# Decoder layer: context loads of the cross-attention issued together in slot 0 of a batch, statistics and variances in earlier slots, and a last stage with wider and fewer VectorE operations

## The edit

In the cross-attention SyncE issues the three loads of a batch's context (256 KB each) ahead of slot 0 of a period, where before one was issued behind the bias rows of each of the slots 0, 1 and 2. VectorE's statistics move from slots 5, 6, 7, 9, 10, 11 to slots 3, 3, 5, 6, 7, 9, and the variances from slot 11 to slot 9.

In the last stage the heads are normalised two tiles at a time over eight PSUM banks instead of one tile over two; GpSimd blends the last four of sixteen tiles; the running sum over tiles takes four shifted additions instead of fifteen; the block of a slot comes from rounding instead of a reduction; one of the two index products goes to GpSimd; the found indices take four operations instead of eight (tokens are stored twice, so that one index serves gather and scatter); the rows that are complete before the last expert are turned and copied before that expert's result; and GpSimd adds the residual to the second choice's rows for the last three of four groups, instead of a VectorE addition.

```diff
             def period(i, p):
                 if isinstance(i, int) and p == -1:
                     first_rows()
+                if live(i, p + 4) and (not isinstance(i, int) or p + 4 >= 2):
+                    for r in range(NB):
+                        next_context(i, p + 4, r)
                 for c in range(NC):
                     if live(i, p) and (c + QC < NC or live(i, p + 2)):
                         sp.wait_ge(s_made, NC * seq(i, p) + c + 1)
@@ -929,8 +933,6 @@
                         stack_keys(i, p + 1, c // 2 - 1)
                     if c == 8 and live(i, p + 1):
                         negated_maxima(i, p + 1)
-                    if c < NB and live(i, p + 4) and (not isinstance(i, int) or p + 4 >= 2):
-                        next_context(i, p + 4, c)
                     if c == 7 and live(i, p + 2):
                         next_queries(i, p + 2)
...
-            STATS_AT = (5, 6, 7, 9, 10, 11)
+            STATS_AT = (3, 3, 5, 6, 7, 9)
 
             def period(i, p):
                 for c in range(NC):
@@ -1152,9 +1154,10 @@
                         dve.tensor_reduce(mx1[:], mx[:], AX.X, ALU.max).then_inc(g_max, 1)
                     if c == 6 and live(i, p + 1):
                         negate(i, p + 1)
-                    if c in STATS_AT and later(i, p + 4):
-                        statistics(i, p + 4, 2 * STATS_AT.index(c))
-                    if c == 11 and later(i, p + 4):
+                    for t in range(NC // 2):
+                        if STATS_AT[t] == c and later(i, p + 4):
+                            statistics(i, p + 4, 2 * t)
+                    if c == 9 and later(i, p + 4):
                         variance(dve, start, seq(i, p + 4))
...
+            last = slice(NT - 4, NT)
+            pool.wait_ge(less_made, 1)
+            pool.tensor_tensor(x1[:, last, :], x1[:, last, :], x1[:, last, :], ALU.add).then_inc(less_made, 1)
+            pool.wait_ge(less_made, 2)
+            pool.wait_ge(sig_out, 1)
+            pool.tensor_tensor(gated[:, last, :], gated[:, last, :], x2[:, last, :], ALU.mult).then_inc(less_made, 1)
+            pool.wait_ge(less_made, 3)
+            pool.tensor_tensor(gated[:, last, :], gated[:, last, :], x1[:, last, :], ALU.add).then_inc(less_made, 1)
 
             pool.wait_ge(index_made, 1)
-            pool.wait_ge(kept, 64)
+            pool.tensor_tensor(parts[:, :, 0:NQ], inside, strided(C("high")[0:TP], [[1, TOPK * NT], [0, NQ]]),
...
+            for n in range(1, 4):
+                part = picked[:, 1, 4 * n:4 * n + 4, :]
+                pool.wait_ge(second_weighted, 4 * (n + 1))
+                pool.tensor_tensor(part, part, x2[:, 4 * n:4 * n + 4, :], ALU.add).then_inc(less_made, 1)
...
-                if t >= 2:
-                    pe.wait_ge(att_out, t - 1)
+                if t >= 8 and t % 2 == 0:
+                    pe.wait_ge(att_out, t - 6)
                 for l in range(2 * VH):
                     at = 128 * l - VW * (l % 2)
-                    mm = pe.transpose(psum[0:TP, t % 2, at:at + 128], o[:, t, l, :], ident)
-                mm.then_inc(oT_made, 1)
+                    mm = pe.transpose(psum[0:TP, t % 8, at:at + 128], o[:, t, l, :], ident)
+                if t % 2:
+                    mm.then_inc(oT_made, 1)
+            pe.wait_ge(att_out, NT)
...
-                if e >= 1:
+                if e >= 1 and e < E:
                     outcome(e - 1)
-
-                whole = e - 1 if e < E else E
-                if e == E:
-                    pe.wait_ge(z_out, E)
-                elif whole > 0:
-                    pe.wait_ge(z_out, whole)
-                while whole > 0 and turned < NQ and (turned + 2) * TP <= whole * CAP:
-                    n = turned // 2
-                    if n >= 2:
-                        pe.wait_ge(zT_out, n - 1)
-                    for j in range(2):
-                        mm = pe.transpose(psum[0:TP, 6 + n % 2, j * D:(j + 1) * D],
-                                          obT[:, (turned + j) * TP:(turned + j + 1) * TP], ident)
-                    mm.then_inc(zT_made, 1)
-                    turned += 2
+                for whole in ((e - 1,) if e < E else (E - 1, E)):
+                    if whole == E:
+                        outcome(E - 1)
+                    if whole > 0:
+                        pe.wait_ge(z_out, whole)
+                    while whole > 0 and turned < NQ and (turned + 2) * TP <= whole * CAP:
+                        n = turned // 2
+                        if n >= 2:
+                            pe.wait_ge(zT_out, n - 1)
+                        for j in range(2):
+                            mm = pe.transpose(psum[0:TP, 6 + n % 2, j * D:(j + 1) * D],
+                                              obT[:, (turned + j) * TP:(turned + j + 1) * TP], ident)
+                        mm.then_inc(zT_made, 1)
+                        turned += 2
...
-            for t in range(NT):
-                dve.wait_ge(oT_made, t + 1)
-
-                p = psum[0:TP, t % 2, :]
-                own.link(dve.reciprocal(strided(rden[:, t % 2, :], [[4, 4], [1, 4]]),
-                                        strided(p, [[32, 4], [128, 4]], HD)))
-                dve.tensor_tensor(strided(att[:, t, :], [[4 * HD, 4], [HD, 4], [1, HD]]),
-                                  strided(p, [[32, 4], [128, 4], [1, HD]]),
-                                  strided(rden[:, t % 2, :], [[4, 4], [1, 4], [0, HD]]), ALU.mult)\
-                   .then_inc(att_out, 1)
+            for g in range(NT // 2):
+                dve.wait_ge(oT_made, g + 1)
+                p, over = psum[0:TP, 2 * (g % 4), :], rden[:, g % 2, :]
+                own.link(dve.reciprocal(strided(over, [[8, 4], [1, 8]]), strided(p, [[32, 4], [128, 8]], HD)))
+                dve.tensor_tensor(strided(att[:, 2 * g, :], [[HD, 4], [4 * HD, 8], [1, HD]]),
+                                  strided(p, [[32, 4], [128, 8], [1, HD]]),
+                                  strided(over, [[8, 4], [1, 8], [0, HD]]), ALU.mult).then_inc(att_out, 2)
...
-            own.link(dve.tensor_tensor(gated[:], gated[:], x2[:], ALU.mult))
-            own.link(dve.scalar_tensor_tensor(out=gated[:], in0=x1[:], scalar=2.0, in1=gated[:],
-                                              op0=ALU.mult, op1=ALU.add))
+            most = slice(0, NT - 4)
+            own.link(dve.tensor_tensor(gated[:, most, :], gated[:, most, :], x2[:, most, :], ALU.mult))
+            own.link(dve.scalar_tensor_tensor(out=gated[:, most, :], in0=x1[:, most, :], scalar=2.0,
+                                              in1=gated[:, most, :], op0=ALU.mult, op1=ALU.add))
+            dve.wait_ge(less_made, 4)
...
-            own.link(dve.memset(rt[:, 3, 0, :], 0.0))
-            own.link(dve.tensor_copy(rt[:, 4, :, :], psum[0:TP, 2, 0:NT * E].rearrange("p (t e) -> p t e", e=E)))
-            for t in range(1, NT):
-                own.link(dve.tensor_tensor(rt[:, 3, t, :], rt[:, 3, t - 1, :], rt[:, 4, t - 1, :], ALU.add))
+            own.link(dve.tensor_copy(run[:, 0, 9:8 + NT, :],
+                                     psum[0:TP, 2, 0:(NT - 1) * E].rearrange("p (t e) -> p t e", e=E)))
+            for n in range(4):
+                of = run[:, n % 2]
+                own.link(dve.tensor_tensor(run[:, 1 - n % 2, 8:, :], of[:, 8:, :], of[:, 8 - 2 ** n:8 + NT - 2 ** n, :],
+                                           ALU.add))
             own.link(dve.tensor_tensor(rt[:, 4, :, :], psum[0:TP, 1, 0:NT * E].rearrange("p (t e) -> p t e", e=E),
-                                       rt[:, 3, :, :], ALU.add))
+                                       run[:, 0, 8:, :], ALU.add))
...
+            own.link(dve.tensor_scalar(block_of[:], slot, 1.0 / TP, 0.5 - 0.5 / TP, ALU.mult, ALU.subtract))
+            own.link(dve.tensor_scalar(block_of[:], block_of[:], WHOLE, None, ALU.add))
+            own.link(dve.tensor_scalar(block_of[:], block_of[:], WHOLE, None, ALU.subtract))
+            own.link(dve.scalar_tensor_tensor(out=within[:], in0=block_of[:], scalar=-float(TP), in1=slot,
+                                              op0=ALU.mult, op1=ALU.add))
             own.link(dve.tensor_tensor(reached, strided(slot, [[1, Q], [0, NQ + 1]]),
                                        strided(C("edge")[0:TP], [[0, Q], [1, NQ + 1]]), ALU.is_ge))
-            own.mark(dve.tensor_reduce(block_of[:], reached[:, :, 1:NQ], AX.X, ALU.add))
-            own.link(dve.tensor_tensor(inside, reached[:, :, 0:NQ], reached[:, :, 1:NQ + 1], ALU.subtract))
-            own.mark(dve.scalar_tensor_tensor(out=within[:], in0=block_of[:], scalar=-float(TP), in1=slot,
-                                              op0=ALU.mult, op1=ALU.add))
-            for m, name in enumerate(("high", "low")):
-                own.mark(dve.tensor_tensor(parts[:, :, m * NQ:(m + 1) * NQ], inside,
-                                           strided(C(name)[0:TP], [[1, Q], [0, NQ]]), ALU.mult))
-            own.settle()
```

(66 more changed lines are left out.)

## What the kernel has to compute

```python
x = layernorm(x + self_attention(x))               # 16 heads, 4 KV heads, causal window 64
# cross attention: q from LN(x), k and v from LN(ctx), rope on q and k, a bias by position
a = softmax(q @ k.T * SCALE + bias) @ v            # 16 heads of 8, 56 queries, 1500 keys a batch
a = a @ Wout.T + b_out
g = sigmoid(a @ Wgate.T + b_gate)
x = layernorm(x + (g * a + (1 - g) * x))
# experts: top 2 of 8, capacity 280 each
gates = softmax(x @ w_router + b_router); topv, topi = top_k(gates, 2)
pos = cumsum(onehot(topi)) - 1; keep = pos < 280   # place of a token in its expert's buffer
out = gelu(buf @ w1 + b1) @ w2 + b2                # buf: the kept tokens, gathered by expert
y = sum over the two choices of weight * out[expert, pos], over the sum of the weights
x = layernorm(x + y)
```

## Baseline

| what | before |
|---|---|
| median of 3 runs | 1131.09 us (1130.22 to 1131.32) |
| profiled execution: its time, its span | 1126.94 us, 1125.1 us |
| TensorE busy (matmul) | 946.4 us, 84% |
| VectorE, ScalarE, GpSimd busy | 806.8 us, 758.0 us, 762.6 us |
| mean granted TensorE clock | 0.924 of full speed |
| one period in the middle of the trace | 25.4 us |

### One profiled run, no edit

How to read it: one execution, slowest core, us unless ns; L and a number is a source line. 1 busy time by engine, 2 the same in 40 slices (tenths; PEclk the granted TensorE clock), 3 DMA queues, 4 the chain that set the end, 5 groups by cost and what they waited for, 6 DMA issues and landing times. The chain is left out here.

```text
span 1125.1 us, 32197 instructions
## 1 busy us (share of the span) xinstructions
PE 946.4 (84%) x11036; PEld 701.2 (62%) x11036; DVE 806.8 (72%) x1930; ACT 758.0 (67%) x1269; POOL 762.6 (68%) x674
## 2 busy tenths in 40 slices
PE   6985579999999999999999999999999998653670
PEld 4544246677777777677777777777777776553450
DVE  6654588888888888888888888888888772376124
ACT  5643347878888887878888888778888866230324
POOL 6632488888887888888887788888888772010660
PEclk9986589999999999999999999999999999875795
DMA  7101546667676666676766666666766555641114
GB/s 225 57 17 36 115 115 164 176 175 191 171 182 168 177 163 174 160 188 173 183 177 169 181 162 170 164 185 170 187 175 173 141 148 145 210 162 34 37 40 104
DMA packets 82856, 167.22 MB, mean 149 GB/s; under 512 B 25418, under 2 KB 46570, under 8 KB 82296
## 3 DMA queue, kind: packets, MB, share of 16 engines
q1 hardware_dynamic: 80952, 163.36, 55.4%
q0 software_dynamic: 1280, 2.30, 0.7%
q10 hardware_dynamic: 576, 0.92, 0.2%
HBM read 80.58 MB, written 11.86 MB: 82 GB/s over the span
## 5 line engine op out<-in xcount | busy, mean ns | idle before, releaser
L1117 DVE TENSOR_REDUCE b_mx<-psum 128x1 f32<-128x500 f32 x672 | 427.6, 671 | 139.5 <-PE psum L1022 134.9
L1077 ACT ACTIVATE b_prob<-psum 125x896 f32<-125x896 f32 x384 | 352.5, 919 | 110.8 <-PE psum L972 109.0
L1022 PE MATMUL psum<-b_khi,b_qmax 128*128 128x500 f32 x672 | 239.7, 414 | 39.3 <-DVE b_mx L1117 37.0
L972 PE MATMUL psum<-b_qstack,b_stack 123*125 123x224 f32 x1536 | 260.9, 292 | 6.8 <-ACT b_prob L1077 2.5
L972 PEld LDWEIGHTS psum<-b_qstack,b_stack 123*125 123x125 f32 x1536 | 199.4, 188 | 45.8 <-issue 33.6
L955 PEld LDWEIGHTS psum<-b_prob,cross_vx 125*32 125x32 f32 x6144 | 140.5, 109 | 86.7 <-issue 79.8
L1184 POOL TENSOR_TENSOR b_kt<-b_kt,tab 128x500 f32<-128x500 f32 x96 | 120.4, 1254 | 105.9 <-DVE b_kt L1125 105.8
L955 PE MATMUL psum<-b_prob,cross_vx 125*32 125x112 f32 x6144 | 187.6, 262 | 1.5 <-ACT b_o L1060 0.9
L202 ACT ACTIVATE xin<-xin,ctx_shift,ctx_rstd 125x128 f32<-125x128 f32 x384 | 170.7, 489 | 24.5 <-POOL ctx_shift L194 24.5
L1177 POOL TENSOR_TENSOR b_qstack<-b_qs,ct 96x896 fp32r<-96x896 f32 x96 | 159.9, 1680 | 0.0
L1022 PEld LDWEIGHTS psum<-b_khi,b_qmax 128*128 128x128 f32 x672 | 113.1, 194 | 61.7 <-DVE b_mx L1117 55.3
(11 more groups left out here) (201 smaller groups left out, 990.7 us busy)
## 6 DMA issues: line engine op xcount, KB each, us to landing
b_stack<-b_khi SPq DMA_DIRECT2D x256, 187.5 KB, 3.2
b_qstack<-bias_nodes SPq DMA_DIRECT2D x384, 91.0 KB
xin<-ctx_in SPq DMA_DIRECT2D x96, 256.0 KB, 3.5
b_stack<-b_klo SPq DMA_DIRECT2D x128, 187.5 KB, 3.5
c_w<-w SPq DMA_DIRECT2D x2, 2048.0 KB, 12.0
o_sums<-b_o SPq DMA_DIRECT2D x16, 224.0 KB, 3.1
c_o<-o_sums SPq DMA_DIRECT2D x4, 896.0 KB, 7.8
b_qs<-xq_split SPq DMA_DIRECT2D x96, 28.0 KB, 1.9
```

Of the source, the lines that this page charges most:

```text
L972: mm = pe.matmul(psum[0:CH, 2 * (c % 2) + g // 2, GC * (g % 2):GC * (g % 2 + 1)], stack[0:97 + 2 * HAT, n % 2, g, c * CH:(c + 1) * CH], qs ...
L1022: pe.matmul(psum[:, BK + (seq(0, n) * NU + j) % 2, 0:KB], qmax[:, n % 2, :, :].rearrange("p h q -> p (h q)")[:, 128 * m:128 * (m + 1)], kh ...
L1077: act.activation(prob[:, c % 4, :].rearrange("p (a c) -> p a c", a=2), psum[0:CH, 2 * (c % 2):2 * (c % 2) + 2, 0:HALF], ACT.Exp).then_inc( ...
L1117: dve.tensor_reduce(mx[:, m, r:r + 1], psum[:, BK + (seq(0, n) * NU + j) % 2, 0:KB], AX.X, ALU.max)\
```

## Forecast, written ahead of the run

The prediction took TensorE as nearly always busy in the batch pipeline and the last stage as one chain. Savings of 20 us and 7 us sum to 27 us, taken as 26 us: 1105 us, between 1094 and 1121 us.

## Timing with the edit

Run time went up by 6.1%.

| what | before | after |
|---|---|---|
| median | 1131.2 us (1130.2 to 1135.6) | 1202.57 us (1195.5 to 1204.1) |
| ratio after to before, 95% interval | | 1.0611 (1.0559 to 1.0662): slower |
| span of the profiled execution | 1125.1 us | 1199.5 us |
| mean of 31 periods | 25.25 us | 27.60 us |
| from the first turning of the heads to the end | 151.5 us | 147.3 us |

The account below looks back on a forecast made before the run.

Parts of the forecast that it names:

- the stop of about 1.2 us a period: Batch pipeline: TensorE waits for a VectorE reduction to free a bank; keeping 0.7 us over some 29 periods gives 20 us.
- The step that failed: Batch pipeline: 0.95 us of statistics go into slot 3 and the variances into slot 9, where VectorE had gaps.
- The price allowed for the whole move: Batch pipeline: 0.3 to 0.4 us, because the rotation in slot 4, which slot 5's values wait for, ends later.
- the rival that was named: 768 KB context burst ahead of bias rows stops slot 3's scores 1.1 us a period: 1136 us; slower had chance 0.05.
- The last stage: After the batch pipeline: one chain, so steps removed count in full; together 7 us less.
- heads, up to the blend: Last stage: normalisation of heads is bound by TensorE's transposes and gives nothing.
- blend: Last stage: a quarter less of two blend operations of 2.30 us saves 1.1 us.
- running sum: Last stage: running sum over tiles falls from 2.98 us to about 1.3 us, by 1.7 us.
- index steps: Last stage: four small index operations and the reduction by blocks give 1.5 us by estimate.
- from the indices to the first weighted sum (experts, scatters): Last stage: two scatters of about 1.2 us start before the last expert, worth 2 us after the extra turning.
- final norm: Last stage: three additions of 0.70 us go, but the GpSimd addition replacing them waits for ScalarE; counted 0.6 us.

## Looking back

### Why the prediction was wrong

**The main cause.** The change put the variances, four small VectorE operations, beside a run of GpSimd instructions without a gap. Three of the four each waited for a GpSimd instruction to end, so they held VectorE for 4.1 us a period instead of 1.63 us; TensorE, which needs VectorE's reductions to free its banks, then stopped for 2.3 us a time instead of 1.2 us, and the period went from 25.25 to 27.60 us. With the variances alone put back into slot 11, and everything else of the change kept, the kernel took 1100.92 us instead of 1202.57 us, with a period of 24.42 us. So this one line costs 3.18 us a period, over 31 periods 98.7 us, and without it the changed kernel is 2.8% faster than the kernel before.

**The longer stop is only half of the loss.** Against the kernel before, the 31 periods took 72.7 us more. TensorE's time without a product is 35.4 us of that. The other 37.3 us are its busy time for the same 9257 products, 775.0 us instead of 737.7 us. In these periods the granted clock was 0.97 of full speed instead of 1.00: it stood at its lower level (0.50, 1.2 GHz) for 47.8 us in twelve stretches, each of which began no later than 2.5 us after the end of a stop of 2.1 to 2.3 us. With the variances back in slot 11 the clock is 1.00 over the 31 periods and the busy time 741.4 us. Half of the 47.8 us, some 24 us, is an estimate of what the lower clock cost; what the rest of the 37.3 us comes from was not told apart.

**That it is GpSimd and not the place in VectorE's list** was shown from GpSimd's side: with one GpSimd instruction moved away, and VectorE's program unchanged, the last of the four operations fell from 1.61 to 0.17 us and the kernel from 1202.57 to 1146.83 us. And with the variances moved to slot 7, where GpSimd waits, all four took 0.17 to 0.18 us and the kernel 1126.06 us.

**What waits, and what does not.** The operations that waited take both operands from SBUF, the on-chip memory that holds the tiles. In slot 9 of the changed kernel statistics, with one operand in SBUF, and reductions out of PSUM, the memory of TensorE's results, ran beside GpSimd at their usual 0.24 and 0.67 us. The Trainium skill states the rule: by its page "SBUF — State Buffer", section "Who interferes with whom", a VectorE instruction with two SBUF inputs contends with a GpSimd instruction that reads SBUF, and by its section "SBUF: two separate sides" whichever of the two starts first keeps the other out for the whole of its length. The trace agrees with it: each held operation ended within 0.05 us of a GpSimd instruction's end. One row it leaves open: the operation that started 0.01 us behind a GpSimd instruction, while the one before that was still ending, was not held.

**Right: where TensorE stopped. Partly luck: that moving the statistics gave about what was forecast.** The prediction named the stop of about 1.2 us a period, behind VectorE's work at the end of slot 11, and counted on keeping 0.7 us of it. With the variances in slot 11 the rest of the change shortens the period by 25.25 - 24.42 = 0.83 us, and TensorE's products no longer stand in the list of those that wait for a reduction (300 to 840 us); only weight loads do, for 0.4 us at most. But in that kernel the variances never left slot 11. The statistics did, 0.47 us of the 2.1 us that VectorE was held at the end of that slot, and with them out of the way the variances came earlier in GpSimd's wait, so that the 0.94 us for which their last operation had been held went too. The prediction had counted that wait as work. What each of the two gave was not measured apart.

**Wrong: the price of the variances in slot 9.** The step that failed said that the variances go where VectorE had gaps. The price allowed for the whole move was 0.3 to 0.4 us a period (the sum took off 0.5 us), and the reason given for it was the rotation behind the statistics of slot 3; for the variances in slot 9 nothing was counted. Measured, they held VectorE for 4.1 us there. The prediction took an operation's duration along to its new place as if it were fixed. A row of the kernel before told otherwise: one operation on 12 elements took 1.11 us where its three neighbours of the same size took 0.17 to 0.18 us, and ended at 576.45 us, just behind a GpSimd instruction that ran from 575.15 to 576.42 us. That 1.11 us was already a wait, counted as busy time. What had to be checked was what GpSimd does in slot 9, not whether VectorE is free there.

**Wrong as well: the rival that was named.** The way to the other side was to be 768 KB of context in one burst ahead of the bias rows, at 1.1 us a period, a price that no row was given for. It did not happen: the kernel at 1100.92 us has that burst.

**The last stage: 7 us forecast, 4.2 us measured in the changed kernel.** From the first turning of the heads to the end it took 151.5 us before and 147.3 us after; with the variances in slot 11, and the same last stage, 149.1 us. By steps, read from the two timelines, in us:

| step | forecast gain | measured gain |
|---|---|---|
| heads, up to the blend | 0 | 1.8 |
| blend | 1.1 | -1.1 |
| running sum | 1.7 | 1.8 |
| index steps | 1.5 | 0.6 |
| from the indices to the first weighted sum (experts, scatters) | 2 | 2.0 |
| final norm | 0.6 | -1.0 |

The heads, the running sum and the stretch with the scatters gave what was forecast or more, the other three did not. What was handed to GpSimd gave time back: in the blend and the index steps by the same contention, in the final norm as a wait. The timeline of the blend and of the index products in the changed kernel, and one of GpSimd's additions in the final norm:

```profile
1075.28 1.76 DVE L1572 TENSOR_TENSOR c_gated<-c_gated,c_x 112x1536 f32<-112x1536 f32 x1 [1.98 <-ACT c_x L1503]
1075.39 2.76 POOL L1342 TENSOR_TENSOR c_gated<-c_gated,c_x 112x512 f32<-112x512 f32 x1 [0.60 <-ACT c_x L1503]
1077.07 2.70 DVE L1573 SCALAR_TENSOR_TENSOR c_gated<-x,c_gated 112x1536 f32<-112x1536 f32 x1
1078.23 2.66 POOL L1344 TENSOR_TENSOR c_gated<-c_gated,x 112x512 f32<-112x512 f32 x1
...
1110.64 1.91 POOL L1347 TENSOR_TENSOR c_parts<-c_o,ct 112x640 bf16<-112x640 f32 x1 [29.75 <-DVE c_o L1631]
1111.45 5.05 DVE L1636 TENSOR_TENSOR c_hot<-ct,c_within 112x896 bf16<-112x896 f32 x4
...
1181.77 1.26 POOL L1369 TENSOR_TENSOR c_o<-c_o,c_x 112x512 f32<-112x512 f32 x1 [8.66 <-ACT c_o L1533]
```

GpSimd's operation on 112 x 512 takes 1.26 us in the last row, where VectorE stands still, and 2.76 and 2.66 us beside VectorE in the blend; VectorE's second pass there takes 2.70 us for 1536 elements where 2048 took 2.29 us before. From its start to the first statistics the blend went from 4.65 us to 5.72 us. The four comparisons (the row of 5.05 us) took 4.09 us before. In the final norm the wait for GpSimd's addition, behind ScalarE's weighting, outweighed the additions that went: 21.5 us instead of 20.5 us from the first weighted sum to the end. Why the heads gave 1.8 us was not traced.

**What stays open.** Between the changed kernel and the one with the variances in slot 11 the held time differs by 3.4 us a period (4.1 against 0.7 us), the period by 3.18 us; the two are not the same thing, since part of the held time can fall where TensorE has work, and the lower clock adds to the period. Of the 5.9 us ahead of the first period, 5.4 us were there when the first variance of all began, at 77.7 us instead of 72.3 us, in the self-attention, whose code the change leaves alone. In the three kernels of the experiments, which all have the changed loads, that point came at 72.3, 75.0 and 75.2 us. So it moves without a change to the code there; what moves it was not traced.

### What to carry to other kernels

Before a small VectorE operation with two SBUF operands is moved, look at what GpSimd does at the new place, not only whether VectorE is idle: of four in a row, three here each waited for the end of a GpSimd instruction. And a longer stop of TensorE can cost more than its length: here its work ran at a lower granted clock as well. An operation that lasts several times as long as its neighbours of the same size, and ends with another engine's instruction, may be a wait in disguise, whose duration belongs to the place and not to the operation. The same goes for work handed to GpSimd to relieve VectorE: side by side on SBUF operands the blend took 5.72 us, where VectorE alone had taken 4.65 us.

### What the runs showed of the hardware that was not expected

A wait of VectorE for GpSimd appears in no list of waits; it is inside the duration of the instruction. VectorE's busy time rose from 806.8 to 872.7 us, with 33 instructions fewer. The price of four operations of 0.17 us each ranged from 0.7 us (GpSimd waiting) to 4.1 us (GpSimd without a gap) with nothing but their place in the lists changed.
